# Power attention: the value products of a pair of heads in fewer pieces, the mask ahead of them in odd pairs

## The edit

In even pairs the values of rows 0, 1 and 3 are multiplied in one piece, ahead of `spread` for the next pair, and row 2 alone after `turn_qk`. In odd pairs `mask` comes right after `turn_qk`, then all four rows of values in one piece, then `turn_top`, then the next pair's first scores. The instructions and their number are the same; only TensorE's order changes.

```diff
@@ -1766,12 +1766,9 @@
                         if there(h - 2):
                             turn_y(h - 2)
                         if there(h):
-                            value(h, (0, 1))
+                            value(h, (0, 1, 3))
                         if there(h + 1):
                             spread(h + 1)
-                        if there(h):
-                            value(h, (3,))
-                        if there(h + 1):
                             turn_qk(h + 1)
                         if there(h):
                             value(h, (2,))
@@ -1795,17 +1792,12 @@
                         if there(h + 1):
                             spread(h + 1)
                             turn_qk(h + 1)
-                        if there(h):
-                            value(h, (0,))
-                        if there(h + 1):
                             mask(h + 1)
                         if there(h):
-                            value(h, (1,))
+                            value(h, (0, 1, 3, 2))
                             turn_top(h)
                         if there(h + 1):
                             score(h + 1, "x")
-                        if there(h):
-                            value(h, (3, 2))
```

## The computation

```python
qkvg = x @ w_attn
q, k, v = ...                                  # q: 16 heads, k and v: 8 heads, each used by 2 query heads
log_g = jax.nn.log_sigmoid(6.906768 + qkvg[..., QKV:])
q, k = _rope(q), _rope(k)
log_G = cumsum(log_g, axis=1)
s = einsum('bthd,bshd->bhts', q, k) * scale
logits = 2 * log(abs(s) + 1e-30) + log_G[:, :, :, None] - log_G[:, :, None, :]
logits = where(tril, logits, -inf)
m = max(logits, axis=-1)
a = exp(logits - m)
num = einsum('bhts,bshd->bthd', a, v)
den = sum(a, axis=-1)
y = num / (den + 1e-06)
y = (y - mean(y)) / sqrt(var(y) + 1e-09) * ln_w
out = y.reshape(B, T, 1024) @ w_proj
```

## The kernel as it stood

| what | value |
|---|---|
| median of three runs | 1878.15 us |
| profiled execution, its own time | 1883.32 us |
| span of the profiled execution | 1881.6 us |
| TensorE busy over the span | 1484.5 us (79%) |
| VectorE busy over the span | 1265.1 us (67%) |
| ScalarE busy over the span | 1059.5 us (56%) |
| one period of two pairs, 1299.85 to 1324.37 us | 24.52 us |
| in it: TensorE, VectorE, ScalarE busy | 24.07, 21.22, 17.17 us |
| in it: granted TensorE clock | 1.00 |

### Its profile

The page is one execution under the profiler, slowest core; times in us unless marked ns, Lnnn a source line. Parts: engine busy times, 40 slices in busy tenths (PEclk is TensorE's granted clock), DMA queues, the critical chain, the costliest instruction groups (busy, mean ns, idle before and its releaser), DMA issues. The chain is left out here.

```text
span 1881.6 us, 29947 instructions
## 1 busy us (share of the span) xinstructions
PE 1484.5 (79%) x9624; PEld 1076.8 (57%) x9624; DVE 1265.1 (67%) x2666; ACT 1059.5 (56%) x2657; POOL 681.2 (36%) x688
## 2 busy tenths in 40 slices
PE   3699628964998135956899999999999999985790
PEld 3599613443998125944455555555555555545790
DVE  5665357656654575544688888888888888875551
ACT  4366424443666243643676666776666776654460
POOL 0387378101882753542122222222222222220526
PEclk8699857976999556965899999999999999995895
DMA  6122411010222223310000000000000000001223
GB/s 202 36 69 73 142 47 39 1 37 23 73 73 54 62 65 96 72 46 13 1 1 1 1 1 1 1 1 1 1 1 1 1 1 1 1 1 46 57 58 89
DMA packets 75496, 70.01 MB, mean 37 GB/s; under 512 B 12320, under 2 KB 67632, under 8 KB 75088
## 3 DMA queue, kind: packets, MB, share of 16 engines
q1 hardware_dynamic: 62032, 40.82, 7.1%
q0 software_dynamic: 13312, 27.29, 6.4%
HBM read 42.89 MB, written 25.17 MB: 36 GB/s over the span
## 5 line engine op out<-in xcount | busy, mean ns | idle before, releaser
L627 POOL DMA_INDIRECT m_xg<-xn_rows,m_row_of x224 | 254.4, 1136 | 376.2 <-POOLq L462 274.4
L671 ACT ACTIVATE m_hid<-m_h_ps,m_wb 128x128 f32<-128x128 f32 x896 | 256.5, 369 | 132.8 <-PE m_h_ps L697 132.2
L645 DVE COPY m_wb<-l_experts 128x1156 f32 x224 | 187.9, 841 | 166.4 <-DVE m_ys L657 154.7
L697 PE MATMUL m_h_ps<-m_xg_t,m_wb 128*128 128x128 f32 x1792 | 243.6, 280 | 1.9 <-ACT m_xg_t L665 1.0
L1560 POOL TENSOR_TENSOR pa_y_rstd<-pa_sq_sum,pa_head_eps 128x8 f32<-128x8 f32 x64 | 12.8, 200 | 628.9 <-DVE pa_sq_sum L1524 628.9
L705 PE MATMUL m_y_ps<-m_wb,m_hid 128*128 128x128 f32 x1792 | 237.8, 276 | 1.4 <-ACT m_hid L671 1.4
L1581 ACT ACTIVATE pa_a<-pa_a 128x1024 f32<-128x1024 f32 (+1 forms) x192 | 175.6, 915 | 102.6 <-DVE pa_a L1484 100.3
L1484 DVE SCALAR_TENSOR_TENSOR pa_a<-pa_s_ps,pa_decay 128x1024 f32<-128x1024 f32 (+1 forms) x192 | 197.1, 1040 | 44.0 <-PE pa_o_ps L1715 25.2
L697 PEld LDWEIGHTS m_h_ps<-m_xg_t,m_wb 128*128 128x128 f32 x1792 | 224.0, 196 | 3.9 <-issue 2.7
L705 PEld LDWEIGHTS m_y_ps<-m_wb,m_hid 128*128 128x128 f32 x1792 | 218.9, 193 | 2.1 <-ACT m_hid L671 2.1
L1700 PE MATMUL pa_s_ps<-pa_q_t,pa_k_t 64*128 64x512 f32 (+3 forms) x1024 | 191.5, 472 | 0.9 <-ACT pa_k_t L1614 0.9
(11 more groups left out here) (272 smaller groups left out, 2822.7 us busy)
## 6 DMA issues: line engine op xcount, KB each, us to landing
y_slots<-m_ys SPq DMA_DIRECT2D x224, 64.0 KB, 1.5
l_experts<-in_l_experts_dram SPq DMA_DIRECT2D x2, 4624.0 KB, 15.8
xn_rows<-m_nm_xn SPq DMA_DIRECT2D x24, 256.0 KB, 2.3
m_xg<-xn_rows,m_row_of POOLq DMA_INDIRECT x224, 3.0
stream<-in_x_dram SPq DMA_DIRECT2D x8, 256.0 KB, 5.1
m_yl<-y_slots,m_slot_of POOLq DMA_INDIRECT x128, 2.5
xn_rows<-m_cm_xn SPq DMA_DIRECT2D x8, 256.0 KB, 2.2
out_dram<-stream SPq DMA_DIRECT2D x8, 256.0 KB, 2.3
```

The costliest lines, as they stand in the source:

```text
L627: pool.indirect_dma_start(xg[j % R][:, :], None, net.xn_rows, bass.IndirectOffsetOnAxis(ap=row_of[:, j:j + 1], axis=0)).then_inc(gathered[ ...
L645: c["w_ready"].by(dve.tensor_copy(wb[j % W_RING][:, :], flat(experts.weights[:, bass.ds(e, 1), :])))
L671: last = act.activation(hid[j % 2][:, k, :], h_ps[j % 2][:, k, :], ACT.Gelu, bias=wb[j % W_RING][:, B1_AT + k:B1_AT + k + 1])
L697: last = pe.matmul(h_ps[j % 2][:, k, :], wb[j % W_RING][:, k * P:(k + 1) * P], xg_t[j % 2][:, :], start=True, stop=True, skip_group_check= ...
```

## A guess before measuring

The prediction took TensorE to set the pace, with ScalarE as the other chain in even pairs. Turnover savings against new waits summed to about plus 0.2 us a period, 32 times, 6 us: 1884 us, range 1874 to 1889 us.

## Measured

The edit hardly moved the run time (+0.43%).

With the change the kernel took 1888.3 us (median of 6 runs, 1886.58 to 1890.48) against 1878.63 us (6 runs, 1877.9 to 1880.61): 1.0043 times as long, 95% interval 1.0029 to 1.0056. It is 9.7 us slower.

The account below looks back on a forecast made before the run.

Parts of the forecast that it names:

- the changes between value products and other matmuls: On TensorE, two turnovers in an even pair and four in an odd one, about 0.1 us each, removed: some 0.5 us a period.
- ScalarE's chain takes this back: In even pairs, row 3 ahead of the spread delays ScalarE's chain, turned outputs and next scores: plus 0.2 us.
- the later reduction eats the gain: In odd pairs, turned maxima come about 0.4 us later and scores wait for the reduction: gain between 0 and 0.1 us.
- The sum: Over the attention's periods of two pairs: about plus 0.2 us a period, 32 times, 6 us.
- The way to a faster time: ScalarE's chain has more slack than shown; TensorE keeps 0.5 us a period: about 1863 us; chance of over 0.2% faster 0.2.

## Review

### Why the prediction was right, and which term was off

The change made the kernel 9.7 us slower (1888.3 against 1878.63 us). The attention repeats a period of two pairs 32 times; here its even half runs from the even pair's scores of part y to the odd pair's, its odd half from there to the next even pair's. The main cause is the even pairs: with row 3 of the values moved ahead of the matmul that spreads the gates, ScalarE's decay starts about 0.2 us later, its unbroken chain of 4.4 us ends as much later, and TensorE waits for the last copy of that chain before it turns the outputs. The even half went from 11.73 to 11.94 us. The new even order alone made the kernel 0.4% slower, and with the change left as it is but the spread put in front of rows 1 and 3 the even half fell to 11.67 us and the kernel to 1.0005 times the time of before, no measurable difference. The smaller cause is the odd pairs: with all values ahead of the turned maxima, TensorE has only the next pair's first scores to do while VectorE reduces the maxima, 1.13 us against 1.22 us and the hand-overs, and the scores after that wait 0.35 us in each period (24.52 us before). The new odd order alone made the kernel 0.17% slower; with rows 3 and 2 put back behind the scores the odd half fell from 12.88 to 12.61 us.

Point by point:

- The prediction said that the changes between value products and other matmuls, which the new order removes, are worth about 0.5 us a period to TensorE. The value products bear this out, nearly. In the odd pair one piece takes 2.31 us from start to start (1314.99 to 1317.30), where three took 1.01, 0.80 and 0.80 us in the trace of before: 0.30 us saved, 0.15 us for each piece that is gone. In the even pair 1.88 us (1299.58 to 1301.46) stand against 1.66 and 0.43 us, 0.21 us less, of which 0.15 us is the same saving: with only the odd pairs changed, row 3 by itself took 0.37 us and not 0.43 (the other 0.06 us fits a wait for VectorE's sum, below). That makes about 0.45 us a period. The Trainium skill, in TensorEngine Tiling (Array Packing), Key Properties, says that a change of tiling mode drains TensorE; this trace fits that, in that products of the same size cost less when they follow others of their form (row 3 cost 0.37 to 0.43 us alone and 0.22 us behind rows 0 and 1), but that the cost is a drain no row shows.
- It said that in even pairs ScalarE's chain takes this back, at plus 0.2 us a period. The runs show 0.21 us, by that mechanism. This step decided the sign: TensorE's 0.98 busy share of a period (24.07 of 24.52 us) hid a second chain that was already as long. The 0.06 us that lay between the end of ScalarE's copy and the turned outputs before was no slack, since with the change, where TensorE does wait for the copy, it is 0.06 us too.
- There was one more such tie in the even pair, which the prediction did not name. The transposes of q and k started 0.15 us behind the end of VectorE's sum before (1303.33 to 1303.48) and 0.14 us behind it with the change (1301.76 to 1301.90), as in the odd pair, where TensorE waits for that sum. So part of what the even value products saved was gone at once: from the spread's start to the next start TensorE took 0.32 us before and 0.44 us with the change.
- It said that in odd pairs the later reduction eats the gain, leaving 0 to 0.1 us of it. The mechanism was right, the size was not: the term came out as a loss of 0.09 us. The prediction let the reduction start 0.4 us later, with 0.8 us moved forward and 0.3 to 0.4 us saved; it started 0.48 us later (11.51 against 11.03 us after the odd pair's scores of part y), as only about 0.30 us was saved. TensorE then needed 0.15 us from the reduction's end at 1319.65 to its scores at 1319.80. Before, the reduction had ended 0.53 us ahead of those scores (1320.46 to 1320.99), so 0.48 and 0.15 us together overshoot that gap by 0.1 us. The prediction's own times, 1321.0 against 1320.99, gave no gain either.
- The sum was therefore 0.2 instead of 0.30 us a period, 6 instead of 9.7 us: the direction and the cause were right, the likeliest value was 4 us too low, and the upper end of the range, 1889 us, was only 0.7 us away.
- The way to a faster time, that ScalarE's chain has slack that the rows don't show and TensorE keeps 0.5 us a period, did not happen: ScalarE's copy was waited for in nearly every period (7.1 us over 28 waits between 940 and 1640 us, where there was one wait of 0.2 us before).

### What to carry to other kernels

When an engine is busy nearly all the time, look at what else ends at the same moment: measure from the end of the other engine's chain to the instruction that needs it (here 0.06 us, which is the hand-over itself: no slack), because a reordering that saves time on the busy engine is worth nothing if it feeds that chain later. Work that stands between a producer and the wait for the answer, as the last value products did here, is cover; grouping like with like pays only as far as the cover stays longer than the answer takes. Feed the other engines first, then group what is left.

### What the runs showed of the hardware

In these traces the time from the end of a result to the instruction that waits for it differed with the engine that made it. TensorE started 0.05 to 0.06 us behind the end of ScalarE's copy (1306.28 to 1306.34 with the change, 1306.59 to 1306.64 with the spread moved ahead of rows 1 and 3 of the values), but 0.15 us behind the end of VectorE's reduction (1319.65 to 1319.80), and 0.14 us behind VectorE's sum of q and k: with the change that sum stood in VectorE's timeline as

```profile
1312.61 0.95 DVE L1474 TENSOR_TENSOR pa_qk<-pa_rope_a,pa_rope_b 128x768 f32<-128x768 f32 x1
```

and ended at 1313.56, and the transposes that wait for it started at 1313.70. Beside a term of 0.1 us a period this counts. And TensorE's busy time moved against the kernel's: 0.35 us less of it in a period that became 0.30 us longer, 16.3 us less in a profiled execution of a kernel that was 9.7 us slower.
